# Unread products behind each step of a GRU recurrence on TensorE

**Profile.** One profiled execution on the slowest core, in us unless ns is written; L12 is line 12 of the kernel. 1 busy time (PEld: TensorE's weight loads), 2 busy tenths in 40 slices (PEclk: granted clock), 3 DMA queues, 4 the chain that ended last, 5 costly groups with the idle time before them and its releaser, 6 DMA issues. The chain is left out here.

```text
span 993.7 us, 37702 instructions
## 1 busy us (share of the span) xinstructions
PE 937.7 (94%) x14997; PEld 755.2 (76%) x14997; DVE 694.8 (70%) x2756; ACT 594.5 (60%) x2053; POOL 580.8 (58%) x1274
## 2 busy tenths in 40 slices
PE   5999999999999999998999999877999999999997
PEld 4899999999999999987888888744455566566564
DVE  6887777777777777775666677778882856656665
ACT  5666666666666666666777777767875432332332
POOL 2677766666666666666677765368302655556652
PEclk8555555555555555557999999999999999999999
DMA  9111111111111101113122231010000243334341
GB/s 350 70 25 18 22 25 25 25 17 22 25 25 24 24 16 25 25 27 100 63 85 73 74 128 42 21 42 1 2 2 1 64 121 126 112 111 126 114 129 45
DMA packets 80474, 58.98 MB, mean 59 GB/s; under 512 B 64918, under 2 KB 71576, under 8 KB 79788
## 3 DMA queue, kind: packets, MB, share of 16 engines
q1 hardware_dynamic: 79108, 56.43, 20.2%
q10 hardware_dynamic: 1192, 0.15, 0.1%
HBM read 47.33 MB, written 8.98 MB: 57 GB/s over the span
## 5 line engine op out<-in xcount | busy, mean ns | idle before, releaser
L588 POOL COPY gp<-hq 128x16 f16<-128x16 f16 x256 | 68.9, 269 | 150.5 <-DVE hq L553 150.5
L2007 PE MATMUL gu<-wq_part 128*128 128x512 f16 x648 | 148.7, 379 | 0.0
L628 POOL TENSOR_TENSOR q_part<-q_raw,q_part 128x64 f16<-128x64 f32 x237 | 112.8, 476 | 19.2
L362 PE MATMUL gq<-gp,wq_part 128*128 128x64 f16 x1422 | 120.6, 242 | 0.0
L287 PE MATMUL gr<-hq,w_one 128*128 128x4 f16 x2048 | 118.7, 166 | 0.1
L346 PE MATMUL gq<-gp,raws 128*128 128x64 f16 x1440 | 115.3, 237 | 0.0
L2007 PEld LDWEIGHTS gu<-wq_part 128*128 128x128 f16 x648 | 63.4, 98 | 65.3 <-issue 0.4
L404 ACT ACTIVATE r_scan<-gr 128x8 f32<-128x8 f32 x256 | 46.3, 181 | 109.5 <-PE gr L287 109.4
L2100 ACT ACTIVATE h_hi<-hT 128x512 f16<-128x512 f32 (+1 forms) x56 | 35.3, 630 | 127.1 <-DVE hT L2177 127.1
L626 POOL CAST q_part<-q_raw 128x64 f16<-128x64 f32 x237 | 109.5, 462 | 0.4
L362 PEld LDWEIGHTS gq<-gp,wq_part 128*128 128x128 f16 x1422 | 94.5, 132 | 0.0
(11 more groups left out here) (305 smaller groups left out, 2765.5 us busy)
## 6 DMA issues: line engine op xcount, KB each, us to landing
wf_ffn<-in_wf SPq DMA_DIRECT2D x28, 384.0 KB, 3.1
kh<-k_kept SPq DMA_DIRECT2D x16, 480.0 KB, 3.5
k_kept<-k_made SPq DMA_DIRECT2D x59, 128.0 KB, 2.8
raw_attn<-in_pairs SPq DMA_DIRECT2D x8, 770.0 KB, 4.6
cw_of<-cw_rows SPq DMA_DIRECT2D x9, 512.0 KB, 3.7
shared<-in_wq SPq DMA_DIRECT2D x1, 2056.0 KB, 12.4
q_part<-in_wk SPq DMA_DIRECT2D x1, 2048.0 KB, 16.3
cw_of<-cw_rows SPq DMA_DIRECT2D x4, 448.0 KB, 3.7
```

Source lines behind the costliest of these rows:

```text
L362: mm = pe.matmul(q_bank[t % 2][:, 0:B * QB].rearrange("p (b t) -> p b t", b=B), wq_part[:, w, c, j * P:(j + 1) * P], gp[:, g, j, :, h * QB ...
L588: nc.gpsimd.tensor_copy(gp[:, :, :, :, t].rearrange("p q j b -> p q (j b)"), hq[:, nxt, :, 2::3]).then_inc(h_stored, 1)
L628: nc.gpsimd.tensor_tensor(q_part[:, 1, h, :, :, c], src, q_part[:, 0, h, :, :, c], ALU.subtract).then_inc(q_split, 1)
L2007: mm = pe.matmul(dst[:], w[:, c % 2, cols], y[:, j, halves[hf]], start=(n == 0), stop=(n == 3 * J - 1))
```

**Old kernel.**

- median of 3 runs: 995.46 us (994.83 to 996.39)
- the profiled execution, from its first instruction to its last (its span): 993.7 us
- median less span: 1.8 us
- PE busy: 937.7 us (94%)
- DVE busy: 694.8 us (70%)
- ACT busy: 594.5 us (60%)
- POOL busy: 580.8 us (58%)
- mean granted clock of TensorE: 0.775
- first L548 of the recurrence starts, last one ends: 13.6 us, 454.5 us

**Task.**

```python
def cell(h, x):                       # GRU, 256 steps in time, batch 4, D = 256
    gi = x @ W_ih + b_ih              # inputs' part, known ahead
    gh = h @ W_hh + b_hh              # state's part, [4,256] @ [256,768]
    i_r, i_z, i_n = jnp.split(gi, 3, axis=-1)
    h_r, h_z, h_n = jnp.split(gh, 3, axis=-1)
    r = jax.nn.sigmoid(i_r + h_r)
    z = jax.nn.sigmoid(i_z + h_z)
    n = jnp.tanh(i_n + r * h_n)
    h_new = (1.0 - z) * n + z * h
    return (h_new, h_new)
...
x = x + attention(gru(cond, x))       # causal, 16 heads of 128
x = x + moe_ffn(adaln_attention(x, cond))
```

**Modification.** Behind everything else that TensorE does in a step it now makes some products of 384 columns: 4 in each step of block 0, 2 in a later step that has a query, 3 in one that has none. Their stationary operand is a 128 x 128 piece of `w_one`, the moving one 384 columns of `w_two`. They go to columns 128 to 511 of a bank: in block 0 of `q_bank[1]`, which is not in use yet, later of the other block's `R`, whose columns 0 to 127 take the next block's sums (`SPARE` are the columns that no sum uses). There they are made with `start=False`, which leaves the sums of the bank as they are. They wait for no semaphore and signal none. Nothing reads them. No instruction of the other engines changes.

```diff
-def keep_busy(pe, out, weights, rows, n):
+def keep_busy(pe, out, weights, rows, n, start=True):
     for _ in range(n):
-        pe.matmul(out, weights, rows, start=True, stop=True, skip_group_check=True)
+        pe.matmul(out, weights, rows, start=start, stop=start, skip_group_check=True)
...
     GS = WS * HS
+    SPARE = slice(QB * 8, HALF)
...
                     for i in range(len(places)):
                         if k == begin + i * (QB - begin) // len(places):
                             inputs(blk + 1, i)
+                idle = w_two[:, 0, 0:HALF - QB * 8]
+                if blk == 0:
+                    keep_busy(pe, q_bank[1][:, SPARE], w_one[:, 0, 0:P], idle, 4)
+                else:
+                    keep_busy(pe, R[1 - bp][:, SPARE], w_one[:, 0, 0:P], idle, 2 if query_of(t) else 3, start=False)
             keep_busy(pe, R[0][:], w_one[:, 0, 0:P], w_two[:, 0, 0:HALF], 3)
```

**Forecast.** The bound: a 1.71 us step loop and TensorE's equally long work at the low clock. Gains 8.3 + 0.8 + 0.6 less 1.0 make 8.7 us: 993.7 becomes 985.0 profiled, 987 as median; range 983 to 997.

**Effect.** Run time went down by 0.57%.

| | before | changed |
|---|---|---|
| median of 20 runs | 995.52 us (994.25 to 997.39) | 989.44 us (987.46 to 997.67) |
| ratio | | 0.9943, 95% interval 0.9930 to 0.9956 |
| span of the profiled execution | 993.7 us | 987.4 us |

A forecast was written before the change was run, and what follows sets the result against it.

The forecast's parts named there:

- The clock goes high and stays: In the recurrence, the wide products raise TensorE's clock from 0.50 to the high level and hold it there.
- A step gains 0.04 us up to L546: In each step, the scan (formerly L540) starts 0.97 us after the state instead of 1.01; step 1.713 becomes 1.67 us.
- Behind L540 nothing depends on TensorE: In a step's second part, on DVE and ACT, TensorE's speed changes nothing, so the step gains just 0.04 us.
- 207 x 0.04 = 8.3: Recurrence from 100 to 454.6 us: 207 steps gain 0.04 us each, 8.3 us together.
- TensorE is done in time: End of each step at the high clock: with three input products at 0.054 us each, 0.10 us to spare.
- the first rival: Input products keep 0.107 us at the high clock, TensorE bounds 12 of 16 steps: about 995 us; chance 0.18.
- The first 16 steps cost 1.0 us: Block 0, four additions a step: up to 0.2 us over in some eight steps, 1.0 us charged.
- Steps before 100 us give 0.8: Of the 49 steps before 100 us, about 20 free of other delays gain 0.8 us together.
- Behind the recurrence 0.6: Attention's start, 455.9 to 460.3 us: products run at the high clock, cutting TensorE's lead before ACT; 0.6 us gained.
- Low clock and flips: Recurrence: clock stays low, about 1,149 us, chance 0.09; or flips between levels, 990 to some 1,040 us, chance 0.08.

The follow-up runs named there:

- e1_narrow: Changed kernel with the same 547 added products 32 columns wide instead of 384: 1003.3 us, ratio 1.0079 to the kernel before.
- e2_block0: Changed kernel with the wide products only in the first 16 steps, none later: 995.88 us, ratio 1.0015 to the kernel before.
- e12_from16: Changed kernel with the wide products only from step 16 on, none in block 0: 991.76 us, ratio 0.9960 to the kernel before.
- e5_one: Changed kernel with one wide product behind each step from step 16 on, instead of two or three: 989.2 us, ratio 0.9940 to the kernel before.
- e4_after_nosplit: Changed kernel with POOL's subtraction of the query's second part replaced by a memset to zero: 984.87 us, ratio 0.9897 to the kernel before.
- e9_pool_late: Changed kernel, POOL's state copy after the query's cast and subtraction from step 64 on, except each block's last step: 988.11 us, ratio 0.9932 to the kernel before.
- e6_three: Changed kernel with three wide products behind every step from step 16 on: 995.65 us, ratio 1.0013 to the kernel before.
- e3_before_nosplit: Kernel before the change with POOL's subtraction of the query's second part replaced by a memset to zero: 994.38 us, ratio 0.9990.
- e8_before_pool: Kernel before the change, no added products, with POOL's query cast and subtraction ahead of its state copy: 1005.86 us, ratio 1.0108.

**Why the prediction was right, and where it was off.**

The forecast of 987 us was 2.4 us too low; the mechanism is the one it named, and the term that was mis-sized is the gain of a step.

*The clock goes high and stays:* right. The clock is 1.00 from 16.8 us on through the recurrence, with products at the high level's pace, and e1_narrow, e2_block0 and e12_from16 show that the columns do it, that they must go on, and that they work from the low level too. e5_one shows in one kernel that the step is shorter only while the clock is high.

*A step gains 0.04 us up to L546:* right as far as L546, which starts at 0.97 us. "Behind L540 nothing depends on TensorE" is the statement that failed in effect: what comes behind does not depend on TensorE but on when it starts, because POOL's subtraction pins DVE's L549. Before the change L543 ended at 1.436 us behind the state, the tanh at 1.467, and the pin was hidden. With everything 0.04 earlier the tanh ends at 1.426 and L549 still at 1.436 (medians as above). So 0.010 us of the 0.04 go; the median step is 1.678 and not 1.667. The term "207 x 0.04 = 8.3" measured 207 x 0.027 = 5.6. The pin's part in it is 207 x 0.010 = 2.1 us, shown by e4_after_nosplit and e9_pool_late. The other 0.6 us: 0.04 was rounded up (L546 starts 0.038 earlier by the medians), the third step of each block gained only 0.014 (1.808 to 1.794), and the 15 of the 207 steps ahead of step 64 gained 0.2 us together.

*TensorE is done in time:* right. Contiguous 64 columns are 0.029 us apart, 384 columns 0.163, the input products at a stride 0.056, where 0.054 was taken and 0.107 was the other bound: the stride's price follows the array's clock. That settles the first rival; e6_three, which overruns by one product, shows what an overrun looks like.

*The first 16 steps cost 1.0 us:* 0.63, but for another reason. The first two steps had their four products at the low level,

```profile
13.38 1.44 PE L47 MATMUL gq<-w_two,w_one 128*128 128x384 f16 x4
...
14.62 0.29 PE L288 MATMUL gr<-hq,w_two 128*128 128x4 f16 x4
...
15.41 1.44 PE L47 MATMUL gq<-w_two,w_one 128*128 128x384 f16 x4
...
17.41 0.81 PE L47 MATMUL gq<-w_two,w_one 128*128 128x384 f16 x4
```

and took 2.03 and 2.00 us instead of 1.79 and 1.69: 0.55 us. The other 14 steps took 25.4 us in both kernels, so there the added products cost about what the clock gave. A single profile is a weak witness for this term. In e5_one and e6_three, whose block 0 is the changed kernel's, the first two steps took 1.78 and 1.69 us and the block 29.0 and 28.9; and the block of the kernel before, 28.8 us in its profile, took 29.4 in e12_from16 and 29.6 in e3_before_nosplit, without an added product.

*Steps before 100 us give 0.8:* the 33 steps from the end of block 0 to 100 us gave 1.15, blocks 1 to 3 as a whole 1.4.

*Behind the recurrence 0.6:* right. ACT's line against the earlier trace rows:

```profile
452.51 0.20 ACT L1002 ACTIVATE root<-ones_attn 1x1 f32<-1x1 f16 x1
452.62 0.57 ACT L972 ACTIVATE vh<-OB 128x512 f16<-128x512 f32 x1
```

It starts 6.40 us earlier than before, where the recurrence's last state came 5.74 earlier: 0.66 us, and the idle 0.57 before it is gone.

*The sum:* on the profiles 0.5 us lost before the first state (13.57 against 14.06, in transfers and splitting that the change doesn't touch), 0.6 in block 0, then 1.4 and 5.5 gained, and 0.5 to 0.7 behind: 6.3 us.

*Low clock and flips:* a low step was priced at 0.61 us over the kernel before and 0.65 over a high one, and the price is real (2.29 us for a low step in e12_from16 against 1.68). The clock never stayed low in the changed kernel's profile, but three of its 20 executions were 5 to 8 us longer at a lower mean clock. They have no trace; they look like the profile of e2_block0, in which the clock fell within block 0. One number of the forecast is off here: with 0.65 us lost in each low step, 8.7 us are gone after 13 low steps, which are some 30 us of the recurrence and not 13.

**What to carry to other kernels.**

A serial loop that leaves TensorE at its low clock can be sped up by products nobody reads, but only by what the clock takes off the loop's own chain (here 0.04 of 1.71 us), and only while they fit: one product of 0.16 us too many gave all of it back. Before pricing such a gain, look at the operation that ends just ahead of the one that gains: here one with 0.03 us of slack took a quarter. When an instruction's end stays put while its start moves, look for another engine's instruction that overlaps both, and when moving that one, look for who waits for what is queued behind it. And take a clock row of 1.00 for high only where the distance between products agrees.

**What the runs showed of the hardware that was not expected.**

- The clock row and the mean granted clock can read 1.00 while TensorE runs at the low level: in e8_before_pool's profile they do so throughout the recurrence, with products of 64 columns 0.053 us apart as in the kernel before.
- TensorE busy for 99% of a stretch at the low clock (390 of 393 us) is possible. In the changed kernel it was high with the busy row at 99% too, so the busy row doesn't tell the two apart.
- Products of 4 and 8 columns hardly speed up with the clock: 0.027 to 0.025 us apart. Those of 64 columns fall from 0.053 to 0.029, those written at a stride from 0.107 to 0.056.
- A DVE instruction of 128x16 elements took 0.219 instead of 0.182 us beside a POOL subtraction that reads SBUF, and 0.182 beside a POOL memset. Beside a POOL copy of 16 elements a partition, which reads SBUF as well, it took 0.183.
- Wide products at the low level are dear: a block of 16 steps with four of them each took 37.2 us with the clock low for most of it, 29.5 with it high for most.
